# Experts' subtraction moved behind the scan, GpSimd's products held back, and three products of the first scan given to GpSimd

## The edit

In the experts the weights are split three steps ahead and no longer two, and those of steps 3 and 4 before layer 1's first scan. In a step VectorE does `gate`, then the scan or the product with C, and only then the subtraction; GpSimd waits for that subtraction before it makes its next product du*B, and its order of `bmul` and `yacc` is another. In layer 0 the products with C of states 4, 8 and 12 are made by GpSimd, from a copy of C that ScalarE takes out of PSUM. In that loop TensorE sums ahead of the spreads of B and C. Around the start a few semaphores are merged and products that keep TensorE busy are put in other places.

```diff
--- before.py
+++ after.py
@@ -42,7 +42,7 @@
 NRAW = 8
 LASTS = STEPS - 2
 FIRST = 3
-AHEAD = 2
+AHEAD = 3
 NSPLIT = 3
 NPAIR = DS // 2
 NB = 4
@@ -54,7 +54,10 @@
 TERNARY = {3: (0, 0), 5: (0, 1), 7: (0, 2), 9: (0, 3), 12: (1, 0), 15: (1, 1), 18: (1, 2), 21: (1, 3)}
 
 
-WARM_FIRST = [4, 4, 4]
+LENT = (4, 8, 12)
+
+
+WARM_FIRST = [4, 4, 3, 2, 8]
 WARM = [26, 8, 18, 4, 1, 18, 3, 24, 1, 22, 2]
 LN_EPS = 1e-5
 Q_EPS = 1e-5
@@ -144,6 +147,7 @@
         dtlo = sb("dtlo", [DR, L])
         zero = sb("zero", [P, NH, 1])
         Bs = sb("Bs", [P, 2, 2, L])
+        Cs = sb("Cs", [P, 1, L])
         dBu = sb("dBu", [P, NB, NH, L])
         hs = sb("hs", [P, 3, NH, L])
         prod = sb("prod", [P, 3, NH, L])
@@ -207,6 +211,14 @@
 
             return PS[:, dt_bank[ly], :].rearrange("p (h t) -> p h t", h=NH)
 
+        def wait_prod(eng, k):
+
+            lent = sum(i <= k for i in LENT)
+            if k + 1 - lent:
+                eng.wait_ge(sm("cmul0"), k + 1 - lent)
+            if lent:
+                eng.wait_ge(sm("cmul0_lent"), lent)
+
         S = {}
 
         def sm(name):
@@ -240,12 +252,12 @@
             sp.dma_start(pa[:], a["pa"]).then_inc(sm("ld_a"), 16)
             sp.dma_start(pb2[:, PB2C:], a["pb2"][:, PB2C:PB2A]).then_inc(sm("ld_ident"), 16)
             sp.dma_start(pb1[:, 0:NH * XP], a["pb1"][:, 0:NH * XP]).then_inc(sm("ld_xp0"), 16)
-            sp.dma_start(dtw[:], a["dtw"]).then_inc(sm("ld_dt"), 16)
+            sp.dma_start(dtw[:], a["dtw"]).then_inc(sm("ld_xp0"), 16)
             sp.dma_start(taps1[:], a["taps1"][:, 0:DC]).then_inc(sm("ld_taps1"), 16)
             sp.dma_start(pb2[:, 0:PB2C], a["pb2"][:, 0:PB2C]).then_inc(sm("ld_b2"), 16)
             for i in range(3):
                 sp.dma_start(onehot[i * BC:(i + 1) * BC], a["identb"][0:BC, 0:BC]).then_inc(sm("ld_sel"), 16)
-            sp.dma_start(taprow, a["taps1"][0:1, DC]).then_inc(sm("ld_cb1"), 16)
+            sp.dma_start(taprow, a["taps1"][0:1, DC]).then_inc(sm("ld_sel"), 16)
             sp.dma_start(pb1[:, NH * XP:], a["pb1"][:, NH * XP:]).then_inc(sm("ld_x"), 16)
             sp.dma_start(hadw[:], a["pb2"][:, PB2A:]).then_inc(sm("ld_had"), 16)
             sp.dma_start(identb[:], a["identb"]).then_inc(sm("ld_identb"), 16)
@@ -298,6 +310,13 @@
                 pool.tensor_tensor(dBu[:, n % NB], du[ly], Bs[:, m % 2, k % 2:k % 2 + 1, :].broadcast_to([P, NH, L]),
                                    ALU.mult).then_inc(sm("bmul_done"), 1)
 
+            def cmul0_lent(k):
+
+                pool.wait_ge(sm("scan_done"), k + 1)
+                pool.wait_ge(sm("Cs_ready"), LENT.index(k) + 1)
+                pool.wait_ge(sm("ysum0"), k - 2)
+                pool.tensor_tensor(prod[:, k % 3], hs[:, k % 3], Cs[:].broadcast_to([P, NH, L]), ALU.mult).then_inc(sm("cmul0_lent"), 1)
+
             def yacc(m):
 
                 pool.wait_ge(sm("cmul1"), m + 1)
@@ -332,6 +351,8 @@
             pool.wait_ge(sm("du_ready0"), 1)
             for k in range(1, DS):
                 bmul(0, k)
+                if k - 3 in LENT:
+                    cmul0_lent(k - 3)
             pool.wait_ge(sm("zt_ready"), 1)
             pool.tensor_tensor(xn[:], zt[:], xn[:], ALU.mult).then_inc(sm("sz0_ready"), 1)
             for part in range(3):
@@ -353,9 +374,13 @@
                     bmul(1, 0)
                 if s == 1:
                     bmul(1, 1)
-                if j < 2 and c:
-                    bmul(1, 2 * c + j)
-                elif c >= 1:
+                if s >= 2 and s + AHEAD < STEPS:
+                    pool.wait_ge(sm("lo_done"), 2 * (s + AHEAD - FIRST + 1))
+                if j == 2 and c + 1 < NPAIR:
+                    bmul(1, 2 * c + 2)
+                if j == 0 and c:
+                    bmul(1, 2 * c + 1)
+                if j == 1 and c:
                     yacc(c - 1)
             yacc(NPAIR - 1)
 
@@ -424,6 +449,14 @@
                 if m >= 2:
                     act_e.wait_ge(sm("bmul_done"), 2 * (m - 1) - 1)
                 A(Bs[:, m % 2].rearrange("p n t -> p (n t)"), bank(B0), ACT.Copy).then_inc(sm("Bs_ready"), 1)
+
+            def copy_C0(k):
+
+                i = LENT.index(k)
+                act_e.wait_ge(sm("cc0_ready"), k // 2 + 1)
+                if i:
+                    act_e.wait_ge(sm("cmul0_lent"), i)
+                A(Cs[:, 0], PS[:, 2 + (k // 2) % 2, (k % 2) * L:(k % 2 + 1) * L], ACT.Copy).then_inc(sm("Cs_ready"), 1)
 
             def copy_B1(m):
 
@@ -469,14 +502,14 @@
             take_proj(0)
             act_e.wait_ge(sm("ld_b2"), 16)
             A(ctxw[1], ctxw[1], ACT.Copy, scale=0.5).then_inc(sm("ctx1_halved"), 1)
-            softplus_abs(0)
-            softplus_ln(0)
-
-            act_e.wait_ge(sm("ln_ready0"), 1)
-            A(scrap[:], Aneg[:, 0, 0, 0:1], ACT.Exp)
             act_e.wait_ge(sm("zero_ready"), 1)
             for i in range(2):
                 clear_first(DA0[i])
+            softplus_abs(0)
+            softplus_ln(0)
+
+            act_e.wait_ge(sm("ln_ready0"), 1)
+            A(scrap[:], Aneg[:, 0, 0, 0:1], ACT.Exp)
             act_e.wait_ge(sm("delta_ready0"), 1)
             exp_dA(0, 0)
             copy_B0(0)
@@ -484,6 +517,8 @@
             exp_dA(0, 1)
             copy_B0(1)
             for k in range(DS):
+                if k in LENT:
+                    copy_C0(k)
                 if k + 2 < DS:
                     exp_dA(0, k + 2)
                 if k % 2 == 1 and k // 2 + 2 < NPAIR:
@@ -565,6 +600,8 @@
             act_e.wait_ge(sm("lsub_ready"), 1)
             A(probs[:], left[:], ACT.Exp).then_inc(sm("pexp_ready"), 1)
             act_e.wait_ge(sm("delta_ready1"), 1)
+            for s in range(FIRST, 2 + AHEAD):
+                split_hi(s)
             tanh_gate(0)
             act_e.wait_ge(sm("combT_turned"), 1)
             A(combT[:], PS[:, COMB, 0:L], ACT.Copy).then_inc(sm("combT_ready"), 1)
@@ -574,7 +611,6 @@
             clear_first(DA1)
             exp_dA(1, 0)
             copy_B1(0)
-            split_hi(FIRST)
             for s in range(2, STEPS):
                 c, j = divmod(s, CSTEPS)
                 tanh_gate(s)
@@ -686,7 +722,7 @@
             def spread_C0(m):
 
                 if m >= 2:
-                    pe.wait_ge(sm("cmul0"), 2 * (m - 1))
+                    wait_prod(pe, 2 * m - 3)
                 for i in range(2):
                     ins = pe.matmul(PS[:, 2 + m % 2, i * L:(i + 1) * L], pickrow(DS + 2 * m + i), CS[0][:], start=True, stop=True)
                 ins.then_inc(sm("cc0_ready"), 1)
@@ -710,10 +746,10 @@
 
             def ysum(k):
 
-                pe.wait_ge(sm("cmul0"), k + 1)
+                wait_prod(pe, k)
                 for h in range(NH):
                     if k == DS - 1 and h:
-                        pe.wait_ge(sm("cmul0"), DS + h)
+                        pe.wait_ge(sm("cmul0"), DS - len(LENT) + h)
                     ins = pe.matmul(PS[:, Y0, h * L:(h + 1) * L], ident, prod[:, k % 3, h], start=False, stop=(k == DS - 1), skip_group_check=True)
                     if k == DS - 1 or h == NH - 1:
                         ins.then_inc(sm("ysum0"), 1)
@@ -731,15 +767,14 @@
             pe.wait_ge(sm("ld_ident"), 16)
             dt_bias(0)
             warm_up(WARM_FIRST[2])
-            pe.wait_ge(sm("ld_xp0"), 16)
+            pe.wait_ge(sm("ld_xp0"), 32)
             x_proj(0)
-            pe.wait_ge(sm("ld_dt"), 16)
+            warm_up(WARM_FIRST[3])
             dt_proj(0)
             pe.wait_ge(sm("ctx1_halved"), 1)
             pe.wait_ge(sm("taps1_ready"), 2)
-            pe.wait_ge(sm("ld_cb1"), 16)
+            pe.wait_ge(sm("ld_sel"), 64)
             in_proj1(0)
-            pe.wait_ge(sm("ld_sel"), 48)
             pe.wait_ge(sm("mid_ready0"), 1)
             pe.wait_ge(sm("bc_ready0"), 1)
             spread_B0(0)
@@ -753,12 +788,15 @@
             pe.wait_ge(sm("relu_ready0"), 1)
             spread_C0(1)
             for k in range(DS + 2):
+                if k == 1:
+                    pe.wait_ge(sm("u_ready1"), 1)
+                    keep_warm(WARM_FIRST[4], in_bank[1][0])
+                if k >= 2:
+                    ysum(k - 2)
                 if k % 2 == 0 and k // 2 + 2 < NPAIR:
                     spread_B0(k // 2 + 2)
                 if k % 2 == 1 and k >= 3 and k // 2 + 1 < NPAIR:
                     spread_C0(k // 2 + 1)
-                if k >= 2:
-                    ysum(k - 2)
                 if k == 3:
                     x_proj(1)
                 if k == 5:
@@ -861,8 +899,6 @@
                 if s < STEPS:
                     if s == FIRST:
                         spread_B1(1)
-                    if j == 1:
-                        spread_C1(c)
                     if s in (9, 21):
 
                         pe.wait_ge(sm("combB_ready"), c + 1)
@@ -874,6 +910,8 @@
                         spread_B1(c + 1)
                     if j == 2 and c + 1 < NCH:
                         spread_comb(c + 1)
+                    if j == 2 and c:
```

(22 more changed lines are left out.)

## The program it belongs to

```python
delta = softplus(dt_proj_w @ x_dbl[:DR] + dt_proj_b)
def step(state, xs):                                  # 16 states per channel, 256 tokens
    d_t, B_t, C_t, u_t = xs
    dA = jnp.exp(d_t[..., None] * A)
    state = state * dA + (d_t * u_t)[..., None] * B_t[:, None, :]
    y_t = jnp.einsum('ben,bn->be', state, C_t)
    return (state, y_t)
...
def body(acc, ws):                                    # 64 experts
    wgu, wd, we = ws
    gate, up = jnp.split(x @ wgu, 2, axis=-1)
    return (acc + we[:, None] * ((jax.nn.silu(gate) * up) @ wd), None)
...
x = x + tanh(g_xattn[0]) * scan0(ctx, layernorm(x))
x = x + tanh(g_ffn[0])   * experts(layernorm(x))
x = x + tanh(g_xattn[1]) * scan1(ctx, layernorm(x))
x = x + tanh(g_ffn[1])   * ternary_ffn(layernorm(x))
```

## The kernel as it stood

| | before |
|---|---|
| time, median of 3 runs | 210.71 us (210.67 to 211.54) |
| profiled execution, its time | 211.27 us |
| span of the profiled core (core 2, the slowest) | 209.5 us |
| spans of the 8 cores | 206.1 to 209.5 us |
| mean granted TensorE clock of the cores | 0.943 (core 2) to 0.984 |
| busy in the span: PE, DVE, ACT, POOL | 190.2, 181.5, 119.6, 105.8 us |

### One profiled run, no edit

One profiled execution on the slowest core, in us unless ns is written; L12 is line 12 of the kernel. 1 busy time (PEld: TensorE's weight loads), 2 busy tenths in 40 slices (PEclk: granted clock), 3 DMA queues, 4 the chain that ended last, 5 costly groups with the idle time before them and its releaser, 6 DMA issues.

```text
span 209.5 us, 3267 instructions; the slowest of 8 cores (206.1 to 209.5 us)
## 1 busy us (share of the span) xinstructions
PE 190.2 (91%) x1169; PEld 163.1 (78%) x1169; DVE 181.5 (87%) x282; ACT 119.6 (57%) x244; POOL 105.8 (51%) x86
## 2 busy tenths in 40 slices
PE   6899698686999949999999999999999999988894
PEld 5665475554798759999999998999999999866682
DVE  0699987997777199999999999999999999987883
ACT  4588985997231745555775474474575841743231
POOL 1032944779102553675857676666666779051300
PEclk9969669999999877999999999889999999999999
DMA  5999992000000063444544449644440000000000
GB/s 118 243 327 330 360 330 86 0 0 0 3 0 0 0 203 152 160 158 177 184 194 177 161 126 343 185 150 150 150 153 0 0 0 3 0 2 0 3 0 25
DMA packets 5361, 24.38 MB, mean 116 GB/s; under 512 B 857, under 2 KB 1242, under 8 KB 4962
## 3 DMA queue, kind: packets, MB, share of 16 engines
q1 hardware_dynamic: 5346, 24.18, 34.6%
HBM read 24.05 MB, written 0.13 MB: 115 GB/s over the span
## 4 chain that ended last, share of the span: by engine, by line
DVE 54%; PE 14%; issue 14%; POOL 7%; DMA 4%; ACT 3%; SPq 1%; POOLq 1%; DVEq 0%; ACTq 0%
DVE glo L1148 22%; DVE hs L1028 9%; PE banks L808 8%; POOL dBu L298 6%; DVE work L1132 6%; DMA pb<-in_pb 4%; DVE wq L1166 3%; DVE prod L1159 2%; PE banks L717 2%; DVE work L1133 1%; DVE stats L957 1%; PE banks L823 1%; POOL rstd L289 1%; PE banks L931 1%; ACT L613 1%
## 5 line engine op out<-in xcount | busy, mean ns | idle before, releaser
L348 POOL TENSOR_TENSOR work<-work 128x512 f32<-128x512 f32 x22 | 34.6, 1574 | 37.5 <-DVE work L1133 35.6
L298 POOL TENSOR_TENSOR dBu<-du,Bs 128x512 f32<-128x512 f32 x31 | 45.3, 1473 | 15.2 <-ACT Bs L426 13.5
L1148 DVE TENSOR_TENSOR glo<-raw,ghi 128x512 fp32r<-128x512 f32 x42 | 50.0, 1230 | 0.0
L823 PE MATMUL banks<-raw,work 128*128 128x256 f32 x192 | 46.9, 389 | 0.1
L1028 DVE TENSOR_TENSOR_SCAN hs<-banks,dBu 128x512 f32<-128x512 f32 x32 | 38.8, 1213 | 6.6 <-POOL dBu L298 4.7
L823 PEld LDWEIGHTS banks<-raw,work 128*128 128x128 f32 x192 | 35.8, 196 | 4.7 <-DVE work L1141 0.5
L808 PE MATMUL banks<-xTlo,ghi 128*128 128x256 f32 x168 | 36.4, 300 | 3.0 <-DVE glo L1148 3.0
L560 ACT ACTIVATE work<-banks 128x512 f32<-128x512 f32 x24 | 14.3, 597 | 43.1 <-PE banks L808 43.1
L808 PE MATMUL banks<-xThi,ghi 128*128 128x256 f32 x168 | 34.8, 290 | 0.0
L808 PE MATMUL banks<-xThi,glo 128*128 128x256 f32 x168 | 34.7, 289 | 0.0
L808 PEld LDWEIGHTS banks<-xTlo,ghi 128*128 128x128 f32 x168 | 27.4, 199 | 3.8 <-issue 3.4
(11 more groups left out here) (214 smaller groups left out, 251.7 us busy)
## 6 DMA issues: line engine op xcount, KB each, us to landing
raw<-in_experts SPq DMA_DIRECT2D x24, 768.0 KB, 5.5
stage<-in_wffn SPq DMA_DIRECT2D x3, 1024.0 KB, 8.9
taps<-in_taps SPq DMA_DIRECT2D x1, 512.0 KB, 6.8
pb<-in_pb SPq DMA_DIRECT2D x1, 361.5 KB, 7.6
pa<-in_pa SPq DMA_DIRECT2D x1, 306.5 KB, 3.2
pb<-in_pb SPq DMA_DIRECT2D x1, 256.0 KB, 6.4
hadw<-in_pb SPq DMA_DIRECT2D x1, 256.0 KB, 7.0
pb<-in_pb SPq DMA_DIRECT2D x1, 128.0 KB, 4.0
```

What stands on the lines that cost most here:

```text
L298: pool.tensor_tensor(dBu[:, n % NB], du[ly], Bs[:, m % 2, k % 2:k % 2 + 1, :].broadcast_to([P, NH, L]), ALU.mult).then_inc(sm("bmul_done"), 1)
L348: pool.tensor_tensor(av, av, combB[:, c % 2:c % 2 + 1, :].broadcast_to([P, SB, L]), ALU.mult).then_inc(sm("wmul_done"), 1)
L823: ins = pe.matmul(PS[:, DOWN, j * D:(j + 1) * D], act[:, s % 3, t], w3[:, b], start=(s == 0 and b == 0 and j == 0), stop=(s == STEPS - 1 a ...
L1148: v.tensor_tensor(glo[:, s % NSPLIT, :, g], half_of(s, g), ghi[:, s % NSPLIT, :, g].bitcast(F32), ALU.subtract).then_inc(sm("lo_done"), 1)
```

## On the chip

Change in run time: -2.7%.

| | before | after |
|---|---|---|
| time, median | 210.72 us (210.67 to 211.54) | 205.17 us (204.51 to 205.37) |
| ratio to before, 95% interval | 1 | 0.9729 (0.9698 to 0.9760) |
| span of the slowest core | 209.5 us (core 2) | 203.6 us (core 6) |
| mean granted clock of the cores | 0.943 to 0.984 | 0.973 to 0.992 |
| busy: PE, DVE, ACT, POOL | 190.2, 181.5, 119.6, 105.8 us | 187.6, 165.2, 119.7, 100.0 us |

The account below looks back on a forecast made before the run. The prediction took TensorE to become the experts' sole limit. From 210.7 us it took 3.0 (wait before step 3), 1.5 (layer 0) and 1.0 (clock), giving 205.2 us, 8 times in 10 between 202.0 and 208.6.

Parts of the forecast that it names:

- layer 0, put at minus 1.5 us: Layer 0: three products moved from VectorE to idle GpSimd free 2.0 us of VectorE, counted as 1.5 us won.
- That the subtraction was swollen by GpSimd: Experts: GpSimd's SBUF work stretches subtractions to 1220 ns; most of 42 fall to about 700 ns, some 20 us of VectorE.
- That TensorE alone sets the pace, so that little of this reaches the end: Experts: TensorE waits for almost nothing, keeps its pace and becomes sole limit, so little of VectorE's saving shortens the kernel.
- the feared way to a slower kernel: Experts: held-back GpSimd delivers du*B late, stalling scan, gate and TensorE 0.5 us in each of eight chunks; about 212 us.
- The wait of 3.0 us before step 3: Before step 3's products: TensorE's one wait for the subtraction goes with the early split, bringing later work forward 3.0 us.
- The clock: 75 to 90 us: clock at 0.86 lost about 2 us; without TensorE's gap just before, 1.0 us is won.
- The low clock at 130 to 140 us (0.81): 130 to 140 us: TensorE's lowered clock of 0.81 stays or moves; no gain counted.

## Review

### Why the prediction was right in its sum and not in its steps

The forecast was 205.2 us, the kernel takes 205.17 us. That they agree to 0.03 us is luck: layer 0, put at minus 1.5 us, lost 1.4 us, and the split steps of the experts, put at minus 1.0 us, gave 3.7 us; the two misses nearly cancel.

**The main cause of the gain** is that VectorE was freed in the experts, at two places. With the weights of step 3 split ahead of layer 1's first scan, and nothing else changed, the kernel took 207.81 us, 0.9838 of before or 3.4 us less: TensorE no longer waits some 3 us for the subtraction. The rest of the change in the experts takes the twenty-one steps with split weights from 108.25 us (in that kernel) to 104.12 us, 4.1 us more, and what carries it is that GpSimd is held back: with that one wait taken out of the changed kernel it took 213.37 us, 8 us more and slower than before. Against these gains stand 3.2 us that the three products lent to GpSimd in layer 0 lose (202.34 us without them). TensorE's new loop in layer 0, with the sums ahead of the spreads and a few added products, wins 1.1 us (without lent products and with the old loop the kernel took 203.37 us; the 1.1 us are by the ratios to before). The account: minus 3.4, minus 4.1, minus 1.1, plus 3.2 is minus 5.4 us; measured are 5.5.

**That the subtraction was swollen by GpSimd** was right; its size was read wrongly. The prediction took the median, 1220 ns, as the length of most and reckoned some 20 us of VectorE to be freed. The trace has two kinds, about 685 ns and about 1780 ns, one each in a pair, and 1220 is the middle between them. 14.3 us were freed (50.0 to 35.7). The mean before, 1230 ns, would have given the same 20 us; what fell short is the length after, 891 ns in the mean and not 700, because the end of GpSimd's weighting still reaches into the first of a pair, which then takes up to 1.4 us in steps without a scan, and three of the second ones stayed long. Both engines read both operands from SBUF in these operations. The Trainium skill, SBUF — State Buffer, section "Who interferes with whom", says that a VectorE instruction with two inputs in SBUF contends with a GpSimd instruction that reads SBUF; its section "Summary: rules for kernel authors" adds that the second to issue is blocked until the first finishes. The trace agrees: 1793 ns for a subtraction that came while GpSimd's weighting ran, 685 ns for the one that came first. The section "Who interferes with whom" of the Trainium skill's page also says that a VectorE instruction with at most one input in SBUF, outside the modes that use two ports, does not contend; here, too, the trace agrees: all 24 of the gate's second operations, with one input in PSUM, took 0.69 us, and all 32 scans 1.21 to 1.23 us, before the change and after it, when GpSimd's weighting runs beside the scans.

**That TensorE alone sets the pace, so that little of this reaches the end**, was the step that failed most. TensorE was busy 10.00 of 10 us, but VectorE's 9.9 was a limit as well: given the early start alone, TensorE waited seven times for VectorE's product with C and its split steps took 108.3 us, not less. The other cores of the kernel before showed it already: on core 6, at the whole clock, TensorE stood idle for 2.4 of the 107.4 us of the split steps, and on core 3, at 0.95 of the clock, it had no idle time and needed 107.9 us. Two engines near full take turns: what one wins the other takes back, until VectorE is eased. Then TensorE is the sole limit, as the prediction had it: 104.1 us on each of the eight cores, without a wait. Nor did the feared way to a slower kernel come about, the scans waiting for a du*B that the held GpSimd delivers late: on the slowest core no scan of the experts' steps waited for GpSimd. The prediction gave this stretch 1.0 us (of the clock); it gave 3.7 us against before.

**The wait of 3.0 us before step 3** was right in place, cause and size: on cores 4 to 7, at the whole clock from 62 to 72 us, the time from the experts' first product to step 3 fell by 3.2 us (16.6 to 13.4). On cores 0 to 3, whose clock was low there, it fell by 3.8 to 4.0 us.

**The clock** was right in direction: 75 to 90 us ran at 0.86 before and at 1.00 after. Its 1.0 us is near what the cores of the one execution before show between them: from the experts' first product to the last `down`, core 6 at the whole clock took 124.0 us and core 2 took 125.2 us, some 0.9 us of it ahead of step 3 and only 0.4 us behind it. Within the split steps what the clock takes VectorE mostly covers: TensorE's interval from step 3 to step 4 fell from 6.35 to 4.74 us on core 4, but the kernel with the early split alone gave as much back at the next steps, to VectorE. The low clock at 130 to 140 us (0.81), which was to stay or move, was on cores 2 and 3 alone of the eight, and after the change it is on none.

**Layer 0, minus 1.5 us**, failed in sign: its stretch grew by 1.4 us, and the lent products alone made it 3.0 us longer in the median (31.06 to 34.03): 1.8 to 2.2 us on four cores, and nearly 4 us on the four slowest, where TensorE, after waiting for a lent product, did its last sums at a lowered clock. The prediction added busy times: 2.0 us off VectorE, and 13.5 us in which GpSimd was idle. That idle time stood in other places: GpSimd had it while it waited for ScalarE's copy of B, and behind each such wait it was late. A product that it then makes in 1.27 us instead of VectorE's 0.66 delays the next du*B, and TensorE, which sums in order, comes late to layer 1's `dt_proj`, for which ScalarE and then the scan wait. With only state 4 lent, where no scan waits for GpSimd, the kernel still took 203.35 us, 1.5 us by the ratios (0.9649 less 0.9575) over that with none lent; 0.8 us of it are in layer 0, and the rest goes with a low clock in the experts' first steps on the cores of one die.

Still open: whether holding GpSimd back would gain in the old order of a step, which part of TensorE's new loop in layer 0 wins its 1.1 us, and what GpSimd's and TensorE's new orders in the experts give by themselves. None of these was tried.

### What to carry to other kernels

When two engines are both near full in a stretch, easing either alone gives little or hands the wait to the other; look for which wait comes next, and on more than one core: a core at a lowered clock can hide that the other engine is a limit too. Where VectorE and GpSimd both work from SBUF, don't ask how busy they are but whether they meet: put GpSimd's work under VectorE's operations that have an input in PSUM, and hold it back from the others, even by an explicit wait. Before lending work to an idle engine, read what ends its idle time and who, in order, consumes the product: work added behind a late arrival is on the path at once.

### What the runs showed that was not expected

- An operation that stands still for the other engine is counted as busy: 1793 ns for 685 ns of work, on a page that shows one mean of 1230 ns. A min/median/max of 678/1220/1792 was the sign of it.
- A median over cores can lie between two kinds as well: after the change layer 0 took 32.8 to 33.2 us on four cores and 34.8 to 35.0 us on four, and no core took the median of 34.0.
- Taking away one wait of GpSimd, which computes only half of the time, made the kernel 8 us slower (205.17 to 213.37 us): freer is not faster where the engines meet.
- After a stretch in which TensorE was busy 1.72 of 4 us the granted clock fell to 0.60 of full over the next 4 us on one core; on another, busy 2.85 of the same 4 us, it was 1.00 in the next 4, and the stretch up to yg took 35.0 us on the one and 32.8 us on the other.
